# Head masks on the mix instead of on the reciprocals in an attention tile

**Profile.** The page is one execution under the profiler, slowest core; times in us unless marked ns, Lnnn a source line. Parts: engine busy times, 40 slices in busy tenths (PEclk is TensorE's granted clock), DMA queues, the critical chain, the costliest instruction groups (busy, mean ns, idle before and its releaser), DMA issues.

```text
span 386.9 us, 8391 instructions
## 1 busy us (share of the span) xinstructions
PE 358.2 (93%) x3376; PEld 305.0 (79%) x3376; DVE 251.4 (65%) x486; ACT 148.6 (38%) x262; POOL 209.9 (54%) x195
## 2 busy tenths in 40 slices
PE   5979787677989999999999999999999999999996
PEld 3868675445757878898888888888888888888886
DVE  0468459987999885786755575474656556475564
ACT  1222445413664351633343244344334334333221
POOL 1539806988574363929456356546626644653321
PEclk9999969855999999999999999999999999999999
DMA  7920303004001006013032112102210000000011
GB/s 203 352 80 30 110 3 84 2 4 111 30 29 30 2 2 217 3 55 94 16 79 60 27 39 72 56 4 80 54 30 0 1 2 1 2 0 3 0 51 60
DMA packets 11383, 20.07 MB, mean 52 GB/s; under 512 B 1392, under 2 KB 3664, under 8 KB 11344
## 3 DMA queue, kind: packets, MB, share of 16 engines
q1 hardware_dynamic: 11344, 19.52, 16.8%
HBM read 18.47 MB, written 1.05 MB: 50 GB/s over the span
## 4 chain that ended last, share of the span: by engine, by line
PE 76%; DVE 11%; POOL 5%; issue 4%; ACT 2%; DMA 1%; SPq 0%; DVEq 0%; ACTq 0%
PE bank L427 9%; PE bank L428 8%; PE bank L429 8%; PE scores L427 6%; PE scores L428 6%; PE scores L429 6%; PE bank L460 5%; PE bank L462 5%; PE bank L461 5%; PE bank L508 4%; PE scores L461 3%; PE scores L460 3%; PE scores L462 3%; PE scores L564 2%; DVE h L876 1%
## 5 line engine op out<-in xcount | busy, mean ns | idle before, releaser
L782 POOL TENSOR_TENSOR halves<-first,halves 128x512 fp32r<-128x512 f32 x63 | 83.3, 1325 | 114.6 <-ACT halves L714 99.6
L708 ACT ACTIVATE first<-first 128x512 f32<-128x512 f32 x64 | 40.4, 632 | 133.3 <-DVE first L948 133.2
L427 PE MATMUL bank<-xh,whi 128*128 128x512 f32 x160 | 64.3, 402 | 1.4 <-DVE first L948 0.8
L772 POOL TENSOR_TENSOR wlo<-raw,whi 128x512 fp32r<-128x512 f32 x48 | 63.2, 1324 | 1.8 <-ACT whi L693 1.8
L948 DVE TENSOR_SCALAR first<-bank,bias 128x512 f32<-128x512 f32 x40 | 30.0, 750 | 51.2 <-PE bank L429 51.1
L428 PE MATMUL bank<-xl,whi 128*128 128x512 f32 x160 | 62.9, 393 | 0.0
L429 PE MATMUL bank<-xh,wlo 128*128 128x512 f32 x160 | 62.7, 392 | 0.0
L714 ACT CAST halves<-first 128x512 fp32r<-128x512 f32 x64 | 39.5, 619 | 24.0 <-DVE first L961 12.2
L961 DVE SCALAR_TENSOR_TENSOR first<-first 128x512 f32<-128x512 f32 x64 | 47.0, 734 | 1.0 <-issue 0.4
L460 PE MATMUL bank<-whi,halves 128*128 128x256 f32 x152 | 43.1, 284 | 0.5 <-POOL halves L782 0.5
L462 PE MATMUL bank<-whi,halves 128*128 128x256 f32 x152 | 43.0, 283 | 0.0
(11 more groups left out here) (139 smaller groups left out, 720.7 us busy)
## 6 DMA issues: line engine op xcount, KB each, us to landing
raw<-in_wffn SPq DMA_DIRECT2D x40, 256.0 KB, 2.7
raw<-in_x SPq DMA_DIRECT2D x7, 384.0 KB, 6.5
raw<-in_wffn SPq DMA_DIRECT2D x8, 260.0 KB, 2.7
out<-h SPq DMA_DIRECT2D x8, 128.0 KB, 2.0
second<-in_wtok SPq DMA_DIRECT2D x3, 256.0 KB, 4.5
raw<-in_wqkv SPq DMA_DIRECT2D x1, 768.0 KB, 8.0
raw<-in_x SPq DMA_DIRECT2D x3, 128.0 KB, 2.6
wo<-in_wo SPq DMA_DIRECT2D x1, 256.0 KB, 6.6
```

Source lines behind the costliest of these rows:

```text
L427: nc.tensor.matmul(dst, wh, xhi, start=first, stop=False)
L708: nc.scalar.activation(swish[:, at % 2], gate[:, at % 2], ACT.Silu, scale=ALPHA)\
L772: nc.gpsimd.tensor_tensor(wlo[e % 2][:, cols], source_of(e, k), whi[e % 2][:, cols].bitcast(F32), ALU.subtract).then_inc(wlo_ready, 1)
L782: nc.gpsimd.tensor_tensor(al[:, at % 4], act[:, at % 2], ah[:, at % 4].bitcast(F32), ALU.subtract).then_inc(al_ready, 1)
```

**Starting point.**

- median of three runs: 386.38 us
- profiled execution: time, span: 388.7 us, 386.9 us
- TensorE busy: 358.2 us (93%)
- VectorE busy: 251.4 us (65%)
- ScalarE busy: 148.6 us (38%)
- GpSimd busy: 209.9 us (54%)
- TensorE's granted clock, mean: 0.963
- the chain that ended last: TensorE 76%, VectorE 11%, GpSimd 5%, issue 4%

**Computes.**

```python
att_num = jnp.exp(jnp.einsum('bhqd,bhkd->bhqk', q_rope, k_rope) * scale)
att_den = jnp.sum(jnp.exp(jnp.einsum('bhqd,bhkd->bhqk', q, k) * scale), axis=-1, keepdims=True)
att = att_num / att_den
y = jnp.einsum('bhqk,bhkd->bhqd', att, v)
y = y.transpose(0, 2, 1, 3).reshape(B, T, C)
y = jnp.einsum('btc,oc->bto', y, w_out)
h = y + x
```

**Modification.** ScalarE now copies the mix, not the reciprocals, out of PSUM, once with each head mask, as soon as the mix is done. VectorE adds the two halves in SBUF into a new tile `y_raw` and then multiplies `y_raw` by the transposed reciprocals out of PSUM. TensorE's transposes wait for ScalarE's copies. The semaphore `mix_read`, which the first of VectorE's two operations raised, is gone, and who waited for it now waits for `y_ready`, which the second one raises. In ScalarE's list each "rT" becomes a "mix" at the same place; the other lists stay.

```diff
@@ -128,13 +128,13 @@
...
-        ("rT", 0), ("v", 4), ("split", (0, 0)), ("x1T", 5), ("split", (0, 1)), ("scores", 1), ("split", (0, 2)),
+        ("mix", 0), ("v", 4), ("split", (0, 0)), ("x1T", 5), ("split", (0, 1)), ("scores", 1), ("split", (0, 2)),
...
@@ -268,7 +268,7 @@
         den = sb("den", [P, HEADS])
         rden = sb("rden", [P, HEADS])
         rden_d = sb("rden_d", [P, D])
-        rden_t = sb("rden_t", [P, 4, DK, 2, 32])
+        y_raw = sb("y_raw", [P, DK, P])
         stat = sb("stat", [P, 3, NT, 6])
         mv = sb("mv", [P, 3, NT, 2])
         ve = sb("ve", [P, 3, NT, 1])
@@ -305,8 +305,8 @@
         turned, roped = sem("turned"), sem("roped")
         scored, exped, den_ready = sem("scored"), sem("exped"), sem("den_ready")
         mixed, rden_ready, turned_den, y_ready = sem("mixed"), sem("rden_ready"), sem("turned_den"), sem("y_ready")
-        rden_t_ready = sem("rden_t_ready")
-        beta_ready, mix_read = sem("beta_ready"), sem("mix_read")
+        parted = sem("parted")
+        beta_ready = sem("beta_ready")
         lsub_ready, ex_ready = sem("lsub_ready"), sem("ex_ready")
         compared, ranked = sem("compared"), sem("ranked")
         comb_ready, weights_ready = sem("comb_ready"), sem("weights_ready")
@@ -414,7 +414,7 @@
                     pe.wait_ge(freed(job), before[job])
                 if place[job] >= RING:
                     pe.wait_ge(exped, count_before("scores", job))
-                    pe.wait_ge(mix_read, count_before("mix", job))
+                    pe.wait_ge(y_ready, count_before("mix", job))
 
             def quiet(job, count):
 
@@ -445,7 +445,7 @@
                     pe.wait_ge((gate_done, up_done)[src], p if p <= PREFIX else p - 1)
                 if p == PREFIX + 1:
                     pe.wait_ge(free[RING + src], total[RING + src])
-                    pe.wait_ge(mix_read, NT)
+                    pe.wait_ge(y_ready, NT)
                 for c in range(DK):
                     col = (src * DK + c) * INNER + m * P
                     last = split_product((gate_ps, up_ps)[src][buffer_of(p)], whi[e % 2][:, col:col + P],
@@ -552,7 +552,7 @@
                         pe.wait_ge(roped, 4 * (half + 1))
                     quiet(job, 4)
                     if at:
-                        pe.wait_ge(mix_read, at)
+                        pe.wait_ge(y_ready, at)
                     left, right = (kr[half], qn[half]), (qz[half], kz[half])
                     for kind_col, l, r in zip((0, 128), left, right):
                         for c in range(DK):
@@ -580,6 +580,7 @@
                     last.then_inc(mixed, 1)
                 elif kind == "rT":
                     pe.wait_ge(rden_ready, at + 1)
+                    pe.wait_ge(parted, at + 1)
                     quiet(job, DK)
                     for c in range(DK):
                         last = nc.tensor.transpose(scores[:, c, 384:512], rden_d[:, c * P:(c + 1) * P], ident)
@@ -672,13 +673,12 @@
                         last = nc.scalar.activation(e_of[:, :, :, image], s_of[:, :, :, image], ACT.Exp, scale=SCALE,
                                                     bias=const[:, C_APART + image:C_APART + image + 1])
                     last.then_inc(exped, 1)
-                elif kind == "rT":
-                    act_eng.wait_ge(turned_den, at + 1)
-                    turned = scores[:, 0:DK, 384:512].rearrange("p c (j q) -> p c j q", q=32)
+                elif kind == "mix":
+                    act_eng.wait_ge(mixed, at + 1)
+                    both = scores[:, :, 256:384].rearrange("p j (c y q) -> p j c y q", c=DK, y=2)
                     for y, own in ((0, even), (1, odd)):
-                        last = nc.scalar.activation(rden_t[:, :, :, y].rearrange("p j c q -> p c j q"), turned, ACT.Copy,
-                                                    scale=own)
-                    last.then_inc(rden_t_ready, 1)
+                        last = nc.scalar.activation(mixed_sb[:, :, :, y], both[:, :, :, y], ACT.Copy, scale=own)
+                    last.then_inc(parted, 1)
                 elif kind == "rw":
                     act_eng.wait_ge(small_in, 16 * 6)
                     nc.scalar.copy(bdown_r[:], bdown[:])
@@ -853,14 +853,12 @@
                 elif kind == "mix":
                     if at >= 2:
                         arrived(dve, ("proj", at - 2))
-                    dve.wait_ge(mixed, at + 1)
-                    dve.wait_ge(rden_t_ready, at + 1)
-                    nc.vector.tensor_tensor(mixed_sb[:].rearrange("p j c y q -> p j (c y q)"), scores[:, :, 256:384],
-                                            rden_t[:].rearrange("p j c y q -> p j (c y q)"), ALU.mult)\
-                        .then_inc(mix_read, 1)
-                    dve.wait_ge(mix_read, at + 1)
-                    nc.vector.tensor_tensor(yt[:, at % 2].rearrange("p c (j q) -> p j c q", q=32), mixed_sb[:, :, :, 0],
-                                            mixed_sb[:, :, :, 1], ALU.add).then_inc(y_ready, 1)
+                    dve.wait_ge(parted, at + 1)
+                    link(nc.vector.tensor_tensor(y_raw[:].rearrange("p c (j q) -> p j c q", q=32),
+                                                 mixed_sb[:, :, :, 0], mixed_sb[:, :, :, 1], ALU.add))
+                    dve.wait_ge(turned_den, at + 1)
+                    nc.vector.tensor_tensor(yt[:, at % 2], y_raw[:], scores[:, 0:DK, 384:512], ALU.mult)\
+                        .then_inc(y_ready, 1)
                 elif kind == "proj":
                     arrived(dve, job)
                     nc.vector.tensor_tensor(z[:], bank(job)[:, 0:D], x1[:, at], ALU.add).then_inc(freed(job), 1)
```

More of the change, by code:

```diff
@@ L130, in scalar_order @@
         ("q", (0, 1)), ("v", 0), ("k", (0, 1)), ("v", 1), ("v", 2), ("x1T", 4), ("v", 3), ("rw", 0), ("scores", 0),
-        ("rT", 0), ("v", 4), ("split", (0, 0)), ("x1T", 5), ("split", (0, 1)), ("scores", 1), ("split", (0, 2)),
[4 rows of a table removed]
-        ("sil", 1), ("x2T", 4), ("split", (1, 3)), ("router", 0), ("scores", 6), ("ah", 1), ("sil", 2), ("rT", 6),
-        ("sil", 3), ("ah", 2), ("x2T", 5), ("ah", 3), ("sil", 4), ("scores", 7), ("rT", 7), ("sil", 5), ("ah", 4),
+        ("mix", 0), ("v", 4), ("split", (0, 0)), ("x1T", 5), ("split", (0, 1)), ("scores", 1), ("split", (0, 2)),
+        ("x1T", 6), ("x1T", 7), ("mix", 1), ("scores", 2), ("split", (0, 3)), ("split", (0, 4)), ("q", (1, 0)),
+        ("v", 5), ("k", (1, 0)), ("mix", 2), ("q", (1, 1)), ("v", 6), ("scores", 3), ("k", (1, 1)), ("split", (0, 5)),
+        ("mix", 3), ("split", (1, 0)), ("x2T", 0), ("v", 7), ("scores", 4), ("x2T", 1), ("mix", 4), ("split", (1, 1)),
+        ("x2T", 2), ("x2T", 3), ("scores", 5), ("logits", 0), ("sil", 0), ("split", (1, 2)), ("mix", 5), ("ah", 0),
+        ("sil", 1), ("x2T", 4), ("split", (1, 3)), ("router", 0), ("scores", 6), ("ah", 1), ("sil", 2), ("mix", 6),
+        ("sil", 3), ("ah", 2), ("x2T", 5), ("ah", 3), ("sil", 4), ("scores", 7), ("mix", 7), ("sil", 5), ("ah", 4),
         ("ah", 5), ("sil", 6), ("x2T", 6), ("x2T", 7), ("ah", 6), ("cTf", 0), ("sil", 7), ("ah", 7), ("split", (1, 4)),
```

**Forecast.** VectorE was taken as full from 60 to 90 us, TensorE from 100 us to the end; 1.05 + 1.0 + 0.2 + 0.3 - 0.8 - 0.5 = +1.2 us gave 387.6 us, 8 times in 10 between 385.3 and 389.6.

**Effect.** New time over old: 1.0089, so slower.

The changed kernel took 391.44 us, median of four runs (390.21 to 392.21); the kernel before, 386.59 us in the same series. The ratio on record is 1.0089, with a 95% interval of 1.0052 to 1.0127, so 3.4 us more (2.0 to 4.9). A second series, beside the experiments, gave 389.85 us against 387.87 us, ratio 1.0072 (1.0043 to 1.0100): 2.8 us more (1.7 to 3.9).

What follows compares the result with a forecast made beforehand.

Steps and rivals of the forecast that it cites:

- TensorE's new waits: Transposes wait for ScalarE's two copies, which wait for the mix: 1.05 + 1.0 + 0.2 + 0.3 us.
- VectorE's shorter work: Product shrinks to 128x256, 0.27 us less for each tile; counted as -0.8 and -0.5 us.
- Tile 7: Transposes begin 1.05 us later, at about 128.1 us; TensorE, full, has nothing to put in the gap.
- VectorE's gain in tiles 2 to 4: Between 60 and 90 us, where VectorE is full: 0.27 us less for each of three tiles, -0.8 us.
- Tile 5: Near 101 us, same sequence as tile 7 on a full TensorE: +1.0 us.
- Tile 6: Copies also stand behind a table load, but TensorE has idle time there: +0.2 us.
- VectorE's gain for two later tiles: The 0.27 us less for each tile also counts for about two tiles after 2 to 4: -0.5 us.
- TensorE stays full from 100 us to the end: From 100 us TensorE is full, 10.00 of 10 us, and stays full to the end of the kernel.
- Tiles 0 to 4, TensorE's waits: Tile 1's copies stand behind another ScalarE job, its transposes and the next scores slip: +0.3 us; tiles 2 to 4: nothing.

**Why the prediction had the direction right and the size wrong.**

The prediction said 387.6 us, 1.2 us more than before, out of +2.55 us for TensorE's new waits and -1.3 us for VectorE's shorter work. Measured were medians of 391.4 and 389.9 us and ratios of 1.0089 and 1.0072, 2.8 to 3.4 us more. The main cause is TensorE's new wait before the transposes on a full TensorE, in tiles 5 and 7: 0.98 us each in the traces.

**The main cause was named rightly.** For each of 8 tiles TensorE makes the attention scores, later the mix (the product of their exponentials with the values), and then transposes the reciprocals of the denominators; it runs its jobs in order. The transposes write PSUM banks out of which ScalarE copies the mix, and now wait for these copies, and where TensorE is full nothing can stand in the gap. Tile 7 was priced at 1.05 us. With the new way in tile 7 alone the kernel took 0.42% longer (0.17 to 0.67), 1.6 us, and its trace has one gap of 0.98 us; from the mix of tile 7 to the end it is 261.65 to 261.78 us in four traces with the gap and 260.57 to 260.65 us in four without. With the new way in tiles 5 to 7 alone the kernel took 0.58% longer (0.30 to 0.86), 2.2 us, against 2.8 us for the whole change in the same series. With the transposes of tiles 5 and 7 moved behind the next product the loss was 0.37% (0.12 to 0.62) instead of 0.72% (0.43 to 1.00), 1.4 us less, though the intervals overlap.

That the transposes must wait at all is said by the Trainium skill, "PSUM — Partial Sum Buffer", section "PSUM bank collisions raise a hardware error": TensorE writing a bank while another engine reads the same bank in the same partitions is an error and is not arbitrated, whichever columns are used. No run here tried it without the wait.

**The step that failed: VectorE's gain in tiles 2 to 4, counted at 0.8 of the 1.3 us.** The product did shrink as sized, by 0.265 us for each tile (421 for 686 ns). From the scores of tile 0 to those of tile 4 the kernels with the new way in tiles 0 to 4 ("new tiles"; the three others have "old" ones) took 39.5 to 39.9 us in four traces, but 41.04 in the first one after the change, for 40.6 to 41.4 with old tiles. The prediction let that lead last to the end. It was gone 12 us later. In all five traces with new tiles TensorE pauses 1.30 to 2.24 us in the middle of tile 4's scores, waiting for no semaphore, and from their start to the scores of tile 5 it is 12.4 to 12.6 instead of 11.1 us. The pause itself is not what is added: VectorE reaches an add that runs beside GpSimd's weight operations of 1.3 us each later against them, beside the third of three and not the second, and that is 1.2 us. Lead and loss together are +0.3 us, which is within the spread of the traces, and a kernel with the new way in tiles 0 to 4 alone took 0.17% more (-0.10 to +0.45), not less. Without these 0.8 us the prediction's own terms give +2.05 us, at the lower end of the first interval (2.0 to 4.9 us) and inside the second (1.7 to 3.9).

**Tile 5**, forecast at +1.0 us, came to that. The wait of 0.98 us is there, and with it the scores of tile 6 start about 0.9 us later (15.54 against 14.60 us after those of tile 5, means of the three unfilled and the three old traces).

**Tile 6**: the prediction counted +0.2 us for TensorE's wait, since TensorE has idle time there, and -0.5 us of VectorE's gain for two later tiles. Its other sentence, that TensorE stays full from 100 us to the end, does not hold: before the change it was busy 5.99 us of the 8 us from 110 to 118, and VectorE 7.76. TensorE's wait is the longest of all, 2.1 to 2.2 us, since ScalarE's copies stand behind a table load, and at full clock it costs nothing, while VectorE's gain is 0.8 us: VectorE's stretch over tile 6 takes 10.25 us in the five traces with the new way in that tile, with the wait or with the gap filled, and 11.05 us in the three others. Of that 0.25 us is the product; the rest is its sum, 0.84 for 1.37 us. What the prediction had not thought of is the clock: in two of the four traces with the wait the granted clock fell to 0.50, and VectorE's gain was used up, as the way on to the mix of tile 7 was 0.7 to 0.9 us longer. Tiles 5 and 6 together cost +0.2 to +0.4 us at full clock. A kernel with tile 6's transposes moved behind the next product as well had a ratio of 1.0024 (0.9995 to 1.0054), which does not separate it from the one with only tiles 5 and 7 moved (1.0037).

**Tiles 0 to 4, TensorE's waits**, +0.3 us for tile 1 in the forecast: from the scores of tile 0 to those of tile 2 it was on average 17.5 us with new tiles and 15.2 us with old ones, but to those of tile 3 it was 26.8 and 26.7 us. The 2.3 us were made up there, which fits a stretch in which VectorE sets the pace.

**What stays open.** The means of the traces add up to about +1.8 us: +0.3 us up to the scores of tile 5, +0.4 us from there to the mix of tile 7 (one of the three traces has the fall of the clock), +1.1 us behind it. The timed ratios say 2.8 to 3.4 us, with a lower bound of 1.7 us. Where the rest comes from was not shown. Falls of the clock are a weak candidate: in the 25 runs of the kernel before in the second series the mean granted clock does not follow the time (386.99 us at 0.963, 390.28 us at 0.977). What starts the pause in the scores of tile 4 is open too. A packet of the instruction queue starts at 79.5 to 81.0 us in all eight traces, and the matmul behind the pause starts 2.2 to 2.7 us after it. In the three traces with old tiles 0 to 4 the packet begins 0.5 to 1.1 us ahead of these scores, in the five others 0.6 to 1.2 us behind their start. The old ones have a break at nearly the same place, two matmuls further on, but of 0.3 to 0.6 us from one start to the next, and it too ends 2.3 to 2.6 us after the packet's start. This fits instructions that arrive too late for scores that start sooner, but the new tiles also add a wait to each set of transposes, which shifts all instructions behind it, and no run took that apart from the earlier start. The Trainium skill, "Runtime: NRT & Kernel Launch", section "Instruction fetch mechanics", says that instructions come in blocks of 16 KiB and that crossing a block is mostly hidden; the packets here have that size (0.02 MB in the trace's rounding), and a pause of 1.3 to 2.2 us, if it is this, is not hidden.

**What to carry to other kernels.**

A semaphore wait put in front of a short job costs the whole queue behind it: before adding one, look at whether that engine has idle time at that very place, and move the short job behind a product that needs nothing of it. Here 0.98 us of waiting cost 1.1 us on a full TensorE, and 2.2 us of waiting cost nothing where VectorE set the pace and the clock stayed up. Work saved on another engine is a gain only if its lead survives until the stage that sets the end; follow the lead from landmark to landmark, not from a total. When runs of the same kernel differ by 1%, fixed starts in the traces of partly changed kernels separate a microsecond that the times hardly can.

**What the runs showed of the hardware.**

- TensorE paused for 1.3 to 2.2 us in the middle of a row of 32x32 matmuls without a semaphore wait, at the same matmul in five traces (behind the 31st of the 64 plain scores of tile 4), near a packet of the instruction queue.
- Of four traces with an idle stretch of 2.1 to 2.2 us on TensorE, two had a granted clock of 0.92 and 0.65 in the 2 us in which it ended (112 to 114 us) and of 0.50 (1.2 GHz) in the next 2 us; the two others kept 1.00.
- VectorE's sum of two SBUF operands took 0.42 us at its shortest and up to 1.52 us with GpSimd at work; the product with one operand in PSUM took 0.420 to 0.422 us in all eight tiles. The longest sum, GpSimd and VectorE after the change:

```profile
75.89 1.26 POOL L750 TENSOR_TENSOR ropec<-ropec,ropes 128x512 f32<-128x512 f32 x1
75.92 1.52 DVE L857 TENSOR_TENSOR y_raw<-mixed_sb 128x256 f32<-128x256 f32 x1
```

The sum, started 0.03 us after GpSimd's, ends 0.29 us after it. The Trainium skill, "SBUF — State Buffer", section "SBUF: two separate sides", says that a VectorE operation with two SBUF inputs and a GpSimd operation that reads SBUF exclude each other for a whole instruction; by that rule, the trace agrees.
